# Eight groups of gather slots instead of eleven beside the logits of a recommender

**Profiler page.** One profiled execution on the slowest core, in us unless ns is written; L12 is line 12 of the kernel. 1 busy time (PEld: TensorE's weight loads), 2 busy tenths in 40 slices (PEclk: granted clock), 3 DMA queues, 4 the chain that ended last, 5 costly groups with the idle time before them and its releaser, 6 DMA issues.

```text
span 2141.5 us, 32011 instructions
## 1 busy us (share of the span) xinstructions
PE 2063.5 (96%) x12722; PEld 1060.0 (49%) x12722; DVE 1561.3 (73%) x1673; ACT 816.1 (38%) x1009; POOL 1136.2 (53%) x830
## 2 busy tenths in 40 slices
PE   5669999999999999999999999999999999999999
PEld 4545555555555555444444444444444444444444
DVE  8999998888878877454577777787877855644544
ACT  6866676444544545435211212232212122221121
POOL 6675562888688855657366767666776500000000
PEclk9779999999999999999999999999999999999999
DMA  9999997999899988879589999887989975567665
GB/s 317 334 239 294 285 333 247 307 253 256 240 275 239 248 297 280 310 240 340 171 292 329 319 310 313 293 280 257 334 306 349 371 245 167 194 235 235 219 226 182
DMA packets 222050, 586.82 MB, mean 274 GB/s; under 512 B 21840, under 2 KB 121040, under 8 KB 218576
## 3 DMA queue, kind: packets, MB, share of 16 engines
q1 hardware_dynamic: 91424, 264.21, 36.3%
q0 software_dynamic: 77632, 218.16, 35.8%
q10 hardware_dynamic: 52848, 102.41, 12.6%
HBM read 448.21 MB, written 136.48 MB: 273 GB/s over the span
## 4 chain that ended last, share of the span: by engine, by line
PE 81%; DVE 7%; POOL 6%; ACT 3%; issue 2%; DMA 1%; DVEq 1%; SPq 0%
PE banks_ps L1347 46%; PE banks_ps L1240 23%; PE banks_ps L1252 6%; PE banks_ps L1222 6%; POOL gathered L589 4%; DVE row_hots L687 2%; POOL gathered L567 2%; ACT counts L1005 2%; DVE keys L689 2%; ACT counts L999 1%; DMA mid<-emb 1%; DVE ring L694 1%; DMA gathered<-emb,ret_rows 0%; DVE recip L704 0%; PE banks_ps L1270 0%
## 5 line engine op out<-in xcount | busy, mean ns | idle before, releaser
L1240 PE MATMUL banks_ps<-mid,ring 128*128 128x512 f16 x3136 | 724.9, 379 | 1.7 <-ACT mid L1023 1.7
L567 POOL DMA_INDIRECT gathered<-emb,ret_rows x460 | 570.1, 1239 | 285.7 <-DVE gathered L732 127.3
L1347 PE MATMUL banks_ps<-counts,keys 128*128 128x500 f16 x2400 | 510.5, 374 | 0.0
L1347 PE MATMUL banks_ps<-counts,mid 128*128 128x500 f16 x2400 | 508.2, 374 | 0.0
L1240 PEld LDWEIGHTS banks_ps<-mid,ring 128*128 128x128 f16 x3136 | 292.3, 98 | 307.2 <-issue 3.8
L589 POOL DMA_INDIRECT gathered<-emb,ret_rows x184 | 352.1, 1913 | 123.3 <-ACT ring L1013 51.3
L965 DVE SCALAR_TENSOR_TENSOR ring<-banks_ps,out_scale,counts 128x1000 f32<-128x1000 f32 x160 | 201.2, 1257 | 259.7 <-PE banks_ps L1347 258.7
L1347 PEld LDWEIGHTS banks_ps<-counts,mid 128*128 128x128 f16 x2400 | 233.1, 97 | 272.3
L687 DVE TENSOR_TENSOR row_hots<-pair_columns,keys 128x2048 f16<-128x2048 f16 x256 | 313.0, 1223 | 71.8 <-PE banks_ps L1222 70.7
L1347 PEld LDWEIGHTS banks_ps<-counts,keys 128*128 128x128 f16 x2400 | 231.6, 97 | 269.6 <-DVE counts L778 0.2
L1222 PE MATMUL banks_ps<-keys,row_hots 128*128 128x98 f16 x4096 | 279.6, 224 | 62.0 <-DVE keys L689 47.2
(11 more groups left out here) (129 smaller groups left out, 874.5 us busy)
## 6 DMA issues: line engine op xcount, KB each, us to landing
logits<-ring ACTq DMA_DIRECT2D x99, 1000.0 KB, 6.5
ring<-emb_parts SPq DMA_DIRECT2D x147, 512.0 KB, 6.0
counts<-proj_t SPq DMA_DIRECT2D x75, 1000.0 KB, 5.5
counts<-emb SPq DMA_DIRECT2D x14, 1792.0 KB, 10.4
emb_parts<-ring SPq DMA_DIRECT2D x49, 512.0 KB, 6.6
mid<-emb SPq DMA_DIRECT2D x46, 512.0 KB, 8.7
counts<-proj_b SPq DMA_DIRECT2D x75, 250.0 KB, 4.5
gathered<-emb,ret_rows POOLq DMA_INDIRECT x660, 6.3
```

What stands on the lines that cost most here:

```text
L567: pool.indirect_dma_start(slots[group][:, a], None, source, column(block, r * SLOT + a))\
L1240: last = pe.matmul(pooled_ps[:, m], ring_v[:, p % RING, c, part, m * P:(m + 1) * P], cvt[:, p % CVT, c], start=(i == 0 and c == 0 and part ...
L1347: last = pe.matmul(banks_ps[:, logit_bank(n), 0:W], fused[g // 2][:, f, k, at_user:at_user + P], strip_parts[:, t % 2, w, k, :], start=(k ...
```

**Starting point.**

- median of 3 runs: 2142.83 us (2142.32 to 2144.07)
- span of the profiled execution: 2141.5 us
- TensorE matmuls busy: 2063.5 us, 96%
- VectorE busy: 1561.3 us, 73%
- GpSimd busy: 1136.2 us, 53%
- ScalarE busy: 816.1 us, 38%
- DMA: 586.82 MB, mean 274 GB/s
- chain that ended last: PE 81%, DVE 7%, POOL 6%, ACT 3%

**Task.**

```python
mask = (sequence_ids != 0)[..., None]
gathered = item_embeddings[jnp.clip(sequence_ids - 1, 0)]      # 12500 x 512
pooled = jnp.where(mask, gathered, 0.0).sum(axis=1) / jnp.maximum(mask.sum(axis=1), 1)
user_rep = pooled @ W_rec.T + b_rec
retrieved = item_embeddings[retrieved_indices].mean(axis=1)    # 50 of them per user
concat = jnp.concatenate([user_rep, retrieved], axis=1)
gate = jax.nn.sigmoid(concat @ gate_W.T + gate_b)
fused = gate * user_rep + (1.0 - gate) * retrieved
logits = fused @ proj_W.T + proj_b                             # 2048 x 12500
```

**Patch.** Three groups of slots, which lay in the memory of the counts and came free once the last counts had been converted, are taken away, with their semaphores. The batches that took them take the next free ones of the other groups. Up to batch 126 the placement stays as it was; behind it, a batch waits for a later event than before.

```diff
@@ place_batches
-        uses = [0] * (GROUPS + 4)
+        uses = [0] * (GROUPS + 1)
...
-                if done == ADDS_PASS[3]:
-                    free += [(GROUPS + 1 + a, ("cvt",)) for a in range(3)]
@@ pooling_program
-        slots_at = bias_at + 2 * W * 4
-        slots_at += -slots_at % 64
         slots = [gathered[:, SLOT * a:SLOT * (a + 1)] for a in range(GROUPS)]
         slots.append(part_of(mid, 8192, 4096, F32).rearrange("p (a h) -> p a h", a=SLOT))
-        slots += [part_of(counts, slots_at + 4096 * a, 4096, F32).rearrange("p (a h) -> p a h", a=SLOT) for a in range(3)]
-        assert slots_at + 3 * 4096 <= 2 * NQ * G
...
-        gather_in = [sem(f"gather_in{s}") for s in range(GROUPS + 4)]
+        gather_in = [sem(f"gather_in{s}") for s in range(GROUPS + 1)]
@@ gather_batch
-                    elif kind == "cvt":
-                        pool.wait_ge(cvt_made, NG * NP)
```

**Outcome.** The kernel now needs 0.60% more time.

The changed kernel takes 2156.34 us (median of 4 runs, 2154.48 to 2159.06) against 2142.80 us before (4 runs, 2142.32 to 2144.07): 1.0060 times as long, 95% interval 1.0048 to 1.0073, or 13.5 us slower. The profiled execution has a span of 2154.4 us, 12.9 us more than before.

The account below looks back on a forecast made before the run. The prediction took TensorE, busy for all 100 us around 1388 us beside the logits, to set the end. It summed 2142.8 us plus 8 for one idle wait and predicted 2150.5 us, range 2146 to 2156.

Parts of the forecast that it names:

- Slower, by one wait of TensorE for one load: At TensorE's first transpose of the third user group's retrieved rows: idle 8.4 us until their load lands; slower 0.78.
- How far the load moves back: In GpSimd's order, the third group's load, issued at 1379.37 us before, moves back 9.6 us behind batch 211's gathers.
- How long it takes to land: The third group's load still takes 8.4 us to land, 1388.95 to 1397.3 us, against 1.2 us to spare before.
- case for no change: Gathers ahead of the load take 1.25 us each, it lands in 5.1 us, costing 3.5 us: 2146.3 us; same 0.17.
- Only the idle time is paid: At TensorE's transposes of the third group's rows: 8.4 us idle, nothing later to absorb it; the sum adds 8.
- The adds do not wait with six batches of lead: VectorE's adds: six batches are some 22 us, two gathers (3.2 us) and a landing (5.3 us) fit, so waits are rare.
- Small waits elsewhere net near zero: Outside the third group's load, small waits were taken to net near zero, adding nothing to the sum.
- The total: Whole kernel: 2142.8 + 8, predicted 2150.5 us, range 2146 to 2156; slower 0.78, same 0.17, faster 0.05.

**Why the prediction was right, and which of its steps missed.**

**The main cause.** GpSimd issues its work in program order, and with eight groups instead of eleven the load of the third user group's retrieved rows stood behind gathers that wait for later adds. It was issued at 1393.2 instead of 1379.4 us, 2.3 us after TensorE had need of it instead of 9.6 us before. TensorE waited 8.3 us, once, and the lower granted clock behind the wait (0.50) cost another 2.6 us: 11.0 of the 12.9 us by which the span grew. Two runs show that the load's place makes this loss, with either number of groups: with eight groups and the load put three batches earlier the kernel takes 2144.1 us beside 2143.8 for the kernel before (ratio 0.9999, 0.9989 to 1.0009), and with all eleven groups and the load put three batches later it takes 2153.7 us beside the same 2143.8 (1.0048, 1.0032 to 1.0065).

**Slower, by one wait of TensorE for one load: right.** Forecast were 8.4 us of idle time; 8.3 us were measured in the changed kernel, 8.0 us when it ran again.

**How far the load moves back: wrong, 9.6 us forecast.** In the changed kernel the last gathers ahead of the load, batch 211, wait for add 196; that was right. The prediction took the add at 1383.00 us in the trace of before for add 196 and so had the load issued at 1388.95 us. It is add 195: the load stands between batches 211 and 212, each pair of gathers behind it is one batch, and the pair that starts at 1384.49 us behind that add is the second, so batch 213 and not 214. Add 196 and the gathers of batch 214 behind it, in the trace of before:

```profile
1386.90 1.22 DVE L732 TENSOR_TENSOR counts<-counts,gathered 128x1024 f32<-128x1024 f32 x1
...
1389.25 0.95 POOL L567 DMA_INDIRECT gathered<-emb,ret_rows  x1 [0.30 <-issue]
...
1390.50 0.95 POOL L567 DMA_INDIRECT gathered<-emb,ret_rows  x1 [0.30 <-issue]
```

So one more add and two gathers of 0.95 us stand ahead of the load. It moved by 13.8 us; 1.9 of them are the later start of everything in that run, which leaves 11.9 us.

**How long it takes to land: wrong, 8.4 us forecast, 5.9 measured.** The forecast kept the 8.4 us that the load took before. That was the value of the load at its early place, and it is 8.4 again when the load is put back there. At the late places it is 5.3 to 6.3 us, near the 5.1 us that the prediction had assumed in its case for no change. These two errors, 2.3 us too little and 2.5 us too much, cancelled: that the idle time came out within 0.1 us is luck.

**Only the idle time is paid: wrong, the term that was left out.** The granted clock fell from 1.00 to 0.50 during the wait. The 12 matmuls behind it took 4.87 instead of 2.70 us, the transposes 1.09 instead of 0.60; 2.6 us in all. The Trainium skill, in "TensorE: Matmul & The Clock Gate", "What's actually happening", states these two levels, 1.2 GHz after idleness and 2.4 GHz when busy, and has the engine come back to full rate only after it has been busy for a while. The trace agrees: behind the wait, at a granted clock of 0.50, one of these matmuls takes 0.41 us (4.87 for 12), and in an undisturbed stretch of the same trace, at 1.00, it takes 0.21 us (10.30 for 48).

**The adds do not wait with six batches of lead: right.** VectorE's list of waits behind 1060 us has no add waiting for a gather, and from the second transposes to the end TensorE needs the same 749.6 us with eight groups as with eleven. GpSimd waits for adds for 152 us in that stretch of the changed kernel (131 us before), but TensorE waits for nothing of GpSimd's there except this load.

**Small waits elsewhere net near zero: behind 1009 us right, ahead of it open.** TensorE was ready 1.9 us later in the profiled run, 1.7 of them from ahead of 1009 us, where the instructions and the order of the batches are the same in both kernels. One microsecond of it is a wait for the second group's load at 1003 us, whose place did not change; a kernel with eleven groups, in which only the third group's load was put two batches later, has such a wait too, of 0.7 us. The kernel before itself scatters from 2140.8 to 2146.0 us over all its runs. The second group's last transposes, still ahead of all that the change moves, start at 1006.8, 1006.0 and 1005.9 us in the three traces with eleven groups and at 1008.5, 1009.1, 1009.4 and 1005.4 us in the four with eight. One with eight is the earliest of all, but the other three are the latest, so scatter is the likely cause and it was not isolated. The clock granted in the first 300 us differs as well, from 0.77 to 0.90, and does not sort the traces: one at 0.81 is at that point by 1006.0 us.

By medians the changed kernel stands 13.5 and 13.4 us above the kernel before, each time measured beside it, where the wait and the lower clock make 11.0 and 10.1 us of it. With eight groups and the load one batch earlier the same reckoning leaves 3.0 us (10.7 less 7.7), though its trace is of the fastest of its four runs. With eleven groups and the load two or three batches later it leaves -1.1 and -0.7 us, and with eight groups and the load in time, the kernel with the most runs, 0.3 us. Some 2 to 3 us of the changed kernel's time stay open. They are no more than the intervals allow (1.0048 to 1.0073 for the changed kernel, 1.0032 to 1.0065 for the one with eleven groups and the load three batches later), and behind 1009 us no trace has them.

**The total.** Forecast were 2150.5 us, 2146 to 2156. The measured ratio of 1.0060 makes 2155.7 us of the 2142.83 us of before, just inside the range; the median of the four runs, 2156.3 us, lies 0.3 us above it. The direction was right. Of the 8.4 us of idle time the sum took only 8, and the total holds 7.7 (2150.5 less 2142.8). The measured 13.5 us are 5.8 more: 0.6 of idle time that the total had dropped, 2.6 of lower clock, 1.9 by which TensorE was ready later, and 0.7 that the profiled run does not show.

**What to carry to other kernels.**

Before buffers are taken from a run-ahead queue, look at what else the issuing engine has in its program order behind the waits that move: the gathers ran some 22 us ahead of their adds even with eight groups, while the one load behind them had landed 1.2 us ahead of its use with eleven. If the buffers are wanted elsewhere, move that instruction ahead by as many batches as the lead shrinks; here this gave back the loss, to within the 2 us of the interval, for one changed number. Price a wait of a busy TensorE as the wait and the slower matmuls behind it, here 1.6 to 2.9 us more on waits of 6.1 to 8.3 us. A wait of 1.0 us, that of the changed kernel at 1003 us, left the granted clock at 1.00.

**What was not expected of the hardware.**

The surcharge of the lower clock did not grow with the wait: 2.6 us behind 6.3, 1.6 behind 6.1, 2.9 behind 7.8, 2.6 behind 8.3 and 2.1 behind 8.0 us. What differs is the slow work behind the wait: the 12 matmuls there took 4.85, 3.81, 5.13, 4.87 and 4.33 us, against 2.70 at the full clock.

The same load of the same rows took 8.4 us to land when issued some 9.5 us before TensorE was ready, in two kernels, and 5.3 to 6.3 us when issued around or behind that moment, in five. The DMA engines were as busy in both cases (share 0.95 at 357 GB/s from 1380 to 1390 us before, 0.97 at 386 GB/s from 1395 to 1399 us after). One neighbour differs: a store of logits of 1 MB was still under way beside the early load (before, it was issued at 1372.78 us and landed at 1385.10), and at the late places it had landed before the load was issued. Whether it makes the difference was not tried.

One gather near the load takes 2.76 or 2.77 us where its neighbours take 0.95, in every one of these kernels. It is issued while VectorE subtracts the strip's low part (in the changed kernel L770, 2.30 us, two inputs from SBUF). The Trainium skill, "GPSIMD Engine Reference", "Specifications", names SBUF interfaces shared with VectorE and contention with its instructions of two SBUF inputs. The traces agree, and by more than this one gather. In the kernel before, from 1060 us on, each of the 31 gathers issued while such a subtraction had been running for over 0.1 us, and each of the 104 issued so under an add of the retrieved rows (two inputs from SBUF as well), ended 0.81 to 0.85 us behind that instruction. The 97 gathers issued so under a VectorE instruction that takes one of its two inputs from PSUM took 0.94 to 0.97 us, as if it were not there.
